# Six piece buffers, and the turned tokens of the next group copied ahead of the cross products, in the projection of the full attention

**Profiler page.** How to read it: one execution, slowest core, us unless ns; L and a number is a source line. 1 busy time by engine, 2 the same in 40 slices (tenths; PEclk the granted TensorE clock), 3 DMA queues, 4 the chain that set the end, 5 groups by cost and what they waited for, 6 DMA issues and landing times. The chain is left out here.

```text
span 3715.6 us, 115478 instructions
## 1 busy us (share of the span) xinstructions
PE 3408.9 (92%) x47280; PEld 2457.1 (66%) x47281; DVE 2650.9 (71%) x5432; ACT 2090.9 (56%) x2845; POOL 401.8 (11%) x708
## 2 busy tenths in 40 slices
PE   5799999999768999797999999999999997689997
PEld 3467766777535666443688888887888884456664
DVE  4699999999441222556999999999999994512224
ACT  2467777777321333164677777777777775213331
POOL 1000000000124000600000000000000000240006
PEclk7899999999879999898899999999999998799999
DMA  5622222222312121355001100011000101122114
GB/s 176 220 79 65 63 75 67 68 66 78 100 47 84 61 62 57 99 172 170 25 30 36 33 28 28 30 39 32 29 29 30 40 18 63 59 88 62 62 58 139
DMA packets 218073, 257.30 MB, mean 69 GB/s; under 512 B 34961, under 2 KB 184474, under 8 KB 217626
## 3 DMA queue, kind: packets, MB, share of 16 engines
q1 hardware_dynamic: 197236, 215.76, 18.2%
q0 software_dynamic: 12288, 33.57, 2.8%
q10 hardware_dynamic: 8102, 1.43, 0.2%
HBM read 126.41 MB, written 123.73 MB: 67 GB/s over the span
## 5 line engine op out<-in xcount | busy, mean ns | idle before, releaser
L1040 DVE TENSOR_REDUCE mxB<-MB 128x1 f32<-128x512 f32 x2048 | 1326.9, 689 | 9.1 <-PE MB L885 8.2
L1004 ACT ACTIVATE PRB<-SB 128x1024 f32<-128x1024 f32 x1024 | 1047.2, 1026 | 310.0 <-PE SB L885 308.7
L885 PE MATMUL MB<-KSB,QSB 114*32 114x512 bf16 x8192 | 967.4, 387 | 23.8 <-DMA KSB<-kx_pieces 22.8
L885 PE MATMUL SB<-QSB,KSB 116*32 116x512 bf16 x8192 | 709.7, 380 | 0.0
L944 PE MATMUL OB<-PRB,VhB 128*32 128x256 f32 x8192 | 705.7, 380 | 0.9 <-ACT OsbB L996 0.7
L1004 ACT ACTIVATE PRA<-SA 128x1024 f32<-128x1024 f32 (+1 forms) x576 | 562.6, 978 | 232.9 <-PE SA L885 230.5
L1040 DVE TENSOR_REDUCE mxA<-MA 128x1 f32<-128x512 f32 x768 | 504.5, 687 | 59.2 <-PE MA L885 44.9
L885 PE MATMUL MA<-KSA,QSA 96*32 96x512 bf16 (+3 forms) x5120 | 474.9, 356 | 28.7 <-DMA KSA<-k_pieces 18.1
L885 PEld LDWEIGHTS MB<-KSB,QSB 114*32 114x32 bf16 x8192 | 365.8, 95 | 134.6 <-DVE mxB L1040 38.7
L944 PEld LDWEIGHTS OB<-PRB,VhB 128*32 128x32 f32 x8192 | 396.4, 111 | 71.5 <-issue 13.4
L885 PEld LDWEIGHTS SB<-QSB,KSB 116*32 116x32 bf16 x8192 | 369.4, 98 | 75.2 <-ACT PRB L1004 6.9
(11 more groups left out here) (296 smaller groups left out, 3803.1 us busy)
## 6 DMA issues: line engine op xcount, KB each, us to landing
QSA<-q_pieces SPq DMA_DIRECT2D x32, 384.0 KB
QSB<-q_pieces SPq DMA_DIRECT2D x32, 384.0 KB
KSA<-k_pieces SPq DMA_DIRECT2D x31, 384.0 KB
KSB<-k_pieces SPq DMA_DIRECT2D x31, 384.0 KB
slots_in<-zeros SPq DMA_DIRECT2D x9, 1024.0 KB, 6.9
XN_allA<-slots_in SPq DMA_DIRECT2D x72, 128.0 KB, 2.0
slots_out<-XN_allA SPq DMA_DIRECT2D x72, 128.0 KB, 1.7
XN_allB<-slots_in SPq DMA_DIRECT2D x72, 128.0 KB, 2.0
```

Of the source, the lines that this page charges most:

```text
L885: last = nc.tensor.matmul(out[32 * j:32 * j + 32, :], weights[:, 32 * j:32 * j + 32], moving, start=start, stop=stop)
L1004: nc.scalar.activation(PR[(u * NS + x) % NP][:, lo:], SP_[x % 2][:, lo:], ACT.Exp)\
L1040: last = nc.vector.tensor_reduce(out, scores_in, AX.X, ALU.max)
```

**Old kernel.**

| | before |
|---|---|
| time, median of 3 runs | 3711.52 us (3709.32 to 3713.85) |
| the profiled execution's own time | 3717.38 us |
| its span in the profile | 3715.6 us |
| TensorE matmul busy, whole span | 3408.9 us (92%) |
| VectorE busy | 2650.9 us (71%) |
| ScalarE busy | 2090.9 us (56%) |
| mean granted TensorE clock | 0.956 of full |
| projection of the full attention: first q/k product starts | 1578.97 us |
| the last VectorE work on its pieces begins | 1736.6 us |
| the units' first product starts | 1755.92 us |

**Computes.**

```python
q = split(x @ Wq.T + bq)
k = split(x @ Wk.T + bk)
v = split(x @ Wv.T + bv)
q_stp = q @ Wqs.T + bqs
k3 = k @ Wks.T + bks
v3 = v @ Wvs.T + bvs
cross_kv = jnp.cross(k3, v3, axis=-1)
scores = (jnp.einsum('bhqd,bhkd->bhqk', q, k) + jnp.einsum('bhqc,bhkc->bhqk', q_stp, cross_kv)) * temp
```

**Patch.**

`NPC`, the number of piece buffers, becomes the number of results of a group: it stays 4 in the causal attention and goes from 4 to 6 in the full one. In the full attention ScalarE's copy of the next group's turned tokens to `xT` moves ahead of the wait for the cross product; it was behind the first piece of `n` = 5.

```diff
@@ project
     extra = not causal
     NI = 6 if extra else 4
-    NPC = 4
+    NPC = NI
@@ ScalarE, n == 5
                             nc.scalar.activation(V1V2[row:row + XR, :], PE_[1][row:row + XR, :], ACT.Identity,
                                                  bias=big["xb"][row:row + XR, 2:3]).then_inc(s["vv_ready"], 1)
                         middle(n - 1)
+                        if more:
+                            copy_turned(1 - par, g + 1)
                         act.wait_ge(s["cross_ready"], g + 2)
                         nc.scalar.copy(PC[k % NPC][0:rows, 0, :], y[0:rows, :]).then_inc(s["y_ready"], 1)
                         continue
@@ ScalarE, after the loop over n
-                if more:
+                if more and not extra:
                     copy_turned(1 - par, g + 1)
                 middle(NI - 1)
```

**Outcome.** Run time stayed within half a per cent, down by 0.47%.

| | before | after |
|---|---|---|
| time, median of 5 runs | 3711.58 us (3709.32 to 3714.22) | 3693.86 us (3693.33 to 3696.96) |
| ratio, 95% interval | | 0.9953 (0.9938 to 0.9967) |
| the profiled execution: its own time, its span | 3717.38, 3715.6 us | 3693.75, 3692.0 us |
| first q/k product to the units' first product | 176.95 us | 158.29 us |
| of it: start of group 1 to start of group 8 | 137.95 us | 120.72 us |

The kernel is 17.7 us faster by the medians. The two profiled executions differ by 23.6 us in span, of which 18.7 us lie in the stage that was changed. Another 3.1 us had gone before the stage began (1578.97 against 1575.85 us) and 1.8 us after it; two executions differ by that much where nothing was changed (in another execution of the kernel before the stage began at 1575.52 us), and the medians do not bear it out.

A forecast was written before the change was run, and what follows sets the result against it. TensorE was taken to bound the projection, waiting at group boundaries for ScalarE's copy to xT. 13.5 us (boundaries) - 2 (later waits) + 1.2 (tail) = about 13 us gained, 3698.5 us; predicted 3698 us, range 3691 to 3705.

The forecast's parts named there:

- The waits at the start of seven groups: Group boundaries of the projection: TensorE's wait for ScalarE's copy to xT, 1.3 to 3.0 us each, goes to about zero: minus 13.5 us.
- VectorE's end of a group lies closer to the first work of the next: Q/k products after each boundary: TensorE waits later for the next group's first remainder, 0.3 us a boundary, plus 2 us.
- The last group gains about 1.2 us: Last group: 2.79 us of buffer wait falls away, but V1V2 then waits for its matmuls; tail gains about 1.2 us.
- The clock: Q/k products: up to 5 us more won if lower-clock stretches vanish with idle time, as much lost if denser work brings more.
- The strongest way to no gain: TensorE without pauses gets the lower clock for about one whole group, 17 us of matmuls, giving back 13 us: 3712 us.
- The stores, packed closer, are a small risk: Stores of the stage: packed closer by the change, named as a smaller risk than the clock, with no size given.

**Why the prediction was right, and where its sum was off.**

The prediction was 3698 us with a range of 3691 to 3705; 3693.86 us was measured. The main cause of the gain is the one it named: TensorE no longer waits at the start of a group for ScalarE's copy of the turned tokens, seven pauses that made 13.5 us in the profile before and none in the one after. It waits no more because two copies on ScalarE now run ahead of the wait for the cross product, and because ScalarE no longer waits for a store to free one of four buffers. The sum was 13 us where the medians give 17.7 us, and the steps account for it so, against the 18.7 us that the stage (the projection of the full attention, up to the first product of the attention units) gave up in the two profiles:

- *The waits at the start of seven groups, 13.5 us, go to zero.* Right. The copies were reckoned to end over 1 us before the products of the values end; they end 1.25 us before them. Of the two edits, moving the copies alone made the kernel 10.9 us faster (3700.4 us) and six buffers alone 7.7 us (3703.6 us); 17.7 us for both is about their sum, 18.6 us, but the two are not independent: in the profiles each edit alone had already rid the stage of both slow groups (3.4 us, below), so that gain stands twice in the sum, and the copies alone left 4.4 us of new waits inside the groups. With six buffers alone 1.2 us of pause stayed at the start of each group, since the copies still stood behind the cross product. The Trainium skill, "PSUM — Partial Sum Buffer", section "Engine vs sequencer instructions", says that the queues of ScalarE, VectorE and GpSimdE are strict FIFO; the trace agrees, as turned tokens that lay ready were copied only after ScalarE had sat out 1.74 us for VectorE.
- *VectorE's end of a group lies closer to the first work of the next, which makes TensorE wait later: 2 us lost.* This is one of the two terms that were mis-sized. Groups with products at full clock took 16.98 to 17.05 us without their pause before, and take 16.96 to 17.02 us now: the cost is nil, where 0.3 us a group was estimated. A wait of 0.15 to 0.19 us appears ahead of the fifth result's product in five groups, and the group is no longer for it. The mechanism is real all the same. With the copy ahead but only four buffers, where ScalarE begins the operands of the cross product 1.4 us later in a group, that wait is 0.70 us and the later groups are 17.6 to 17.7 us apart. The two added buffers are what keeps it small.
- *The last group gains about 1.2 us.* 1.43 us was measured (39.00 to 37.57 us from its start to the attention units' first product), so the size holds. Of the 2.79 us for which ScalarE had waited on a store there, half came through, since ScalarE's next work, the operands of the cross product, then waits for its own products.
- *The clock: up to 5 us more if the slow products vanish with the pauses, as much lost if denser work brings more of them.* This was left out of the sum and held as an uncertainty to both sides, and it is the term whose omission cost the sum most. Two groups before had q/k products (the 16 that open a group) of 8.99 and 8.91 us where the rest had 7.2 to 7.3 us, with the granted clock at half for most of their first 3 us; the changed kernel has none after the first group, worth 3.4 us. That the clock gives something is not luck, though its size varies by execution. The kernel before showed two again, in other groups, when profiled once more. With both edits kept and a pause of 2.2 us put back ahead of every group, five of seven were slow and the kernel took 3719.67 us. With pauses of 1.2 us (six buffers alone) or nearly none (copy ahead alone, the change) there was no slow group. Apart from the kernel before, each count is that of one profiled execution. The Trainium skill, "TensorE: Matmul & The Clock Gate", section "What's actually happening", says that the clock gate has two levels, set by how busy the array has been recently, and that what it goes by is free-running, so that the point of a transition varies; by that, equal pauses need not have equal effects, and the trace agrees, as pauses of 1.95 us came before a slow group and before a fast one in the same execution (timeline of TensorE, kernel before):

```profile
1640.60 8.91 PE L567 MATMUL PQB<-xTB,WTB 128*128 128x512 f32 x16 [1.95 <-ACT xTB L495]
...
1679.99 7.22 PE L567 MATMUL PQB<-xTB,WTB 128*128 128x512 f32 x16 [1.95 <-ACT xTB L495]
```

- *The strongest way to no gain, the lower clock for a whole group from TensorE working without pause.* The opposite was the case: with 16.8 us of matmuls in a group of 17.0 us the granted clock was 1.00 of full.
- *The stores, packed closer, are a small risk.* They went from 181 to 205 GB/s in groups 2 to 7 to 202 to 240 GB/s, and with two buffers more ScalarE's wait for them at the fifth result of a group fell all the same, from 16.0 to 0.1 us over the stage.

So 13.5 + 3.4 + 1.4 = 18.3 us, and 0.3 us of small differences (0.2 of it in the first group), make the 18.7 us of the stage. The medians' 17.7 us are 1 us less, which is within what single executions differ by (the five runs of the kernel before span 3709.32 to 3714.22 us).

These lines are the first 3 us of a slow group before (PEclk, third from the end, is 0.55) and of a group after (1.00), both windows of the trace; the columns are the window in us, its length, the busy time of TensorE, its weight loads, VectorE, ScalarE and GpSimd with the number of instructions, PEclk, the DMA share, GB/s:

```profile
1640.60:1643.60 3.00, 3.00 (x4) 1.30 (x5) 2.65 (x7) 0.38 (x1) 0.00 (x0) 0.55 0.47 101
```

```profile
1628.60:1631.60 3.00, 3.00 (x8) 1.33 (x7) 2.71 (x5) 1.84 (x4) 0.00 (x0) 1.00 0.25 71
```

Four product records in 3 us before, eight after.

**What to carry to other kernels.**

Where the engine that feeds TensorE has several jobs, look at what stands ahead of the feeding one in its program order: here two copies whose input was ready stood behind a wait of 1.74 us for VectorE, TensorE waited 1.3 to 3.0 us for them in each of seven groups, and moving them alone gained 10.9 us and took no buffer. A second limit close behind the first (here the buffer that a store frees, 7.7 us by itself) is best lifted in the same step, as either edit alone left 6.5 to 9.7 us. And reckon a repeated pause of TensorE of about 2 us at more than its length: here four in seven pauses of 1.95 to 2.99 us cost another 1.7 us each in clock, and five in seven at 2.2 us, but none of fourteen at 1.17 to 1.72 us.

**What the runs showed of the hardware.**

Pauses of TensorE as short as 2 us were followed by the lower clock, which the prediction had left out of its sum. In this stage, with some 17 us of products between pauses, no group was slow after the 14 pauses of 1.17 to 1.72 us (seven with six buffers alone, seven in two executions of the kernel before). After the seven pauses of 1.95 to 2.99 us in those two executions four groups were slow, and after the seven of 2.18 to 2.24 us that were put back into the changed kernel, five. Each slow stretch cost 1.7 us, for example 8.91 against 7.22 us for the same 16 products. These are counts of four executions; what decides between two equal pauses was not tested.

The clock falls behind the pause and not in it: in the kernel before, ahead of the group at 1640.60 us, the granted clock was 1.00 over the 1.95 us of the pause, 0.66 in the first microsecond of products, and 0.50 in the two after it.
